# A Mamba-like block and a top-2 expert layer on one core: activations turned on TensorE and VectorE instead of by DMA transposes, and x loaded ahead of the constants

## The chip, the cores and the metric

The kernel runs on one core of one Trainium2 chip, in one launch. The metric is the device time of the launch in microseconds, taken as the median of several runs. Differences of some 0.2% and more can be told from no change.

## What is computed

x has 16 batches of 512 tokens with 256 features (8192 tokens). The reference, cut to what matters (`ln` is a layer norm without gain):

```python
# attention-like part: a diagonal state-space layer
h = ln(ln(x)) * g_in + b_in
x_ssm, gate = split(clip(h @ W_in.T, -5, 5))              # W_in: 768 x 256
y = scan over the tokens of state = state*decay + x_ssm*B*0.1, clipped, summed with C
x = x + ln(clip((y * tanh(gate)) @ W_out.T)) * g_out + b_out   # W_out: 256 x 384
# expert part
r = ln(x)
probs = softmax(r @ router.T)          # 8 experts
combine = top-2 of probs, as weights
for each expert e: h = r @ w1[e].T     # w1[e]: 1024 x 256 (gate half and up half)
                   out += combine[e] * ((h_up * silu(h_gate)) @ w2[e].T)   # w2[e]: 256 x 512
x = x + out
```

## The kernel before, in words

**Numbers.** TensorE multiplies f16 here. An f32 value is scaled and split into a high f16 half and a low f16 half (the rest), and a product is three matmuls: high x high, low x high, high x low. w_in, w1 and w2 are split so on the chip, and so are the normalized x and the normalized residual r.

**Batches.** Each of the 16 batches passes through these steps (names as in the table AT, line 79): load_x; stats_x (VectorE), root_x (GpSimd, a power of -0.5), norm_x (ScalarE writes xhat); high_x (ScalarE casts xhat to f16), low_x (VectorE subtracts); turn_x (SP, lines 442 to 447: four DMA transposes turn the two halves into xT, feature by token, and the next batch's wait until the projections of this one are done); project_0 to project_5 (TensorE, lines 1198 to 1212, 6 matmuls of 512 columns each, into two PSUM banks PG) with projected_0 to 5 (ScalarE, evicting); clip_in, scan, clip_gate, gated (VectorE); unproject_0 and 1 (TensorE, f32); clip_out, stats_out, root_out, norm_out, gain, residual; then stats_r, root_r, norm_r, turn_r (TensorE transposes of r, line 1175) and copy_r, router, logits, exponentials, choose, ranks, place: each token finds its two rows in a table `placed` in DRAM, sorted by expert. high_r and low_r write the halves of r into rbuf, in the 256 words of a row, all high halves and then all low ones; eight indirect DMAs of GpSimd (scatter_0 to 2) write rows with token number and combine weights to the table.

**Tiles.** 71 tiles of 256 table rows of one expert each are then worked through. load_tile (SP, lines 462 to 483) waits until the rows are placed, and turns a tile's rows with one DMA transpose into xt, fetches token numbers and combine weights into tb (waiting for the output adds of an earlier tile). A tile has three thirds: hidden(j, 0), hidden(j, 1) and combined(j - 1) on TensorE (24, 24 and 24 matmuls of 256 columns, lines 1233 to 1272); gates and y_high on ScalarE, products and y_low on VectorE, one or two thirds behind; two indirect DMAs of GpSimd add the 256 output rows to `out`.

**Passes.** The rows of batches 2, 4, ..., 14 and 15 complete a pass: list_tiles(b) then lists the tiles that are full. The last pass holds tiles 53 to 70; before it, pad rows are stored behind each expert's rows.

**Weights.** For each expert SP loads w1 and w2 to two pairs of staging buffers; ScalarE squares them (the sum sets a power of two as scale) and writes the high half, VectorE the low half.

**Order.** No engine chooses: every engine's instruction order is written out by a planner's table. `AT` gives each step of batch b the section AT[name] + 12 b of a grid; WEIGHTS_AT and WEIGHTS_EVERY do the same for the eight experts; TILES_IN_STEP says how many tiles share each stretch of 12 sections, from TILES_FROM on, and `third_at` spreads their thirds. All engines walk the same grid, each with its own order inside a section (the loops at lines 485, 565, 710, 1075 and 1277), ScalarE's and GpSimd's tile work one third behind TensorE's, VectorE's two. Engines meet by semaphores alone.

**Opening.** SP first issues w_in and nine small constants, the last of them bout, on one semaphore s_const; VectorE and TensorE wait for all of them (lines 777 and 1124). Then come bias matmuls, scaling factors of w_in, its high half wih and low half wil (line 830), and only then the statistics of batch 0.

## Time and profile before

| | |
|---|---|
| median of 3 runs | 992.97 us (991.82 to 993.13) |
| the profiled execution | 992.44 us, span on the core 990.6 us |
| TensorE busy, granted clock | 864.9 us, 0.953 |
| VectorE / ScalarE / GpSimd busy | 631.8 / 530.8 / 518.1 us |
| bytes moved by DMA | 105.14 MB |

The span runs from the first to the last instruction of the core. The profiled execution's own time is 1.8 us more than its span. Matmuls overlap, so that a row's mean duration is longer than the distance between two starts; the distances between starts say what TensorE can take.

### The profile page before, as it was taken

The page shows a single profiled execution, that of the slowest core. Times are in us where ns is not written, and L with a number is a line of the kernel's source. Part 1 is how long each engine was busy: PE and PEld are TensorE (multiplying, and loading weights), DVE is VectorE, ACT ScalarE, POOL GpSimd, SP SyncE. Part 2 cuts the span into 40 slices and gives each one's busy share as a digit, 9 for nine tenths or more (in the row PEclk, how much of TensorE's full clock was granted, in tenths as well). Part 3 has the DMA queues.
Part 4 walks back from the last instruction along what each step waited for, and adds up shares of the span by engine and source line. Part 5 has one row for each costly group of instructions (what it writes and reads, how often), then busy time and mean ns, then how long its engine had stood idle before and what let it go on. Part 6 is the DMA issues. An engine that isn't in the chain of part 4 may idle for free.

```text
span 990.6 us, 23587 instructions
## 1 busy us (share of the span) xinstructions
PE 864.9 (87%) x6711; PEld 694.1 (70%) x6711; DVE 631.8 (64%) x1669; ACT 530.8 (54%) x873; POOL 518.1 (52%) x454
## 2 busy tenths in 40 slices
PE   2467467669999999999999999999989997999994
PEld 2234244247788787878787777878878886888883
DVE  3476887878778778777678776775653542334441
ACT  1665756635756656565656656546444443444442
POOL 0112645536577675766677675655364562444333
PEclk9987778779999999999999999999999998999997
DMA  5565446346485664856565665655355566434530
GB/s 177 127 184 135 151 112 184 93 85 143 94 125 124 97 136 78 161 105 108 110 115 129 98 138 83 116 83 97 56 105 78 88 110 129 59 54 64 68 45 1
DMA packets 192728, 105.14 MB, mean 106 GB/s; under 512 B 138208, under 2 KB 186208, under 8 KB 192608
## 3 DMA queue, kind: packets, MB, share of 16 engines
q1 hardware_dynamic: 157568, 60.98, 27.6%
q0 software_dynamic: 35040, 42.63, 26.4%
q8 instruction: 67, 1.10, 0.5%
q14 instruction: 53, 0.43, 0.1%
HBM read 23.11 MB, written 46.88 MB: 71 GB/s over the span
## 4 chain that ended last, share of the span: by engine, by line
PE 48%; DVE 17%; POOL 9%; ACT 9%; issue 8%; DVEq 3%; DMA 2%; SPq 2%; ACTq 1%; POOLq 0%
PE PU L1161 9%; PE HB L1251 7%; PE HB L1252 7%; PE HB L1254 7%; PE HB L1266 4%; PE HB L1270 4%; PE HB L1268 4%; POOL out L560 3%; POOL rstd L541 3%; DVE xs L869 2%; DVE gate L875 2%; DVE stage L1044 2%; DVEq L1039 2%; DVE stats L762 2%; ACT r L604 2%
## 5 line engine op out<-in xcount | busy, mean ns | idle before, releaser
L560 POOL DMA_INDIRECT out<-stage,tb x142 | 231.7, 1632 | 235.9 <-ACT stage L692 188.0
L1251 PE MATMUL HB<-stage,w1h 128*128 128x256 f16 x1136 | 280.3, 274 | 6.7 <-DMA stage<-placed_rows 6.3
L1252 PE MATMUL HB<-stage,w1h 128*128 128x256 f16 x1136 | 280.4, 274 | 0.0
L1044 DVE SCALAR_TENSOR_TENSOR stage<-HB,up_scale,stage 128x512 f32<-128x512 f32 x142 | 106.5, 750 | 201.1 <-ACT stage L675 161.8
L1254 PE MATMUL HB<-stage,w1l 128*128 128x256 f16 x1136 | 217.7, 273 | 0.0
L531 POOL DMA_INDIRECT placed_rows<-rbuf,slot x128 | 167.7, 1310 | 74.8 <-DVE rbuf L1006 39.9
L683 ACT CAST stage<-stage 128x512 f16<-128x512 f32 x142 | 87.6, 617 | 203.3 <-DVE stage L1044 200.2
L541 POOL TENSOR_TENSOR rstd<-var,mhalf 128x4 f32<-128x4 f32 x48 | 76.2, 1588 | 146.6 <-DVE var L773 82.4
L675 ACT ACTIVATE stage<-HB,w_inv 128x512 f32<-128x512 f32 x142 | 97.4, 686 | 98.7 <-PE HB L1254 85.3
L1251 PEld LDWEIGHTS HB<-stage,w1h 128*128 x1136 | 112.5, 99 | 26.0 <-issue 8.6
L1252 PEld LDWEIGHTS HB<-stage,w1h 128*128 x1136 | 111.5, 98 | 17.9
L1254 PEld LDWEIGHTS HB<-stage,w1l 128*128 x1136 | 111.6, 98 | 13.2
L1051 DVE TENSOR_TENSOR stage<-stage,stage 128x512 f16<-128x512 f32 x142 | 97.7, 688 | 36.1 <-ACT stage L683 34.7
L1161 PE MATMUL PU<-wo,gate 128*128 128x256 f32 x384 | 99.9, 415 | 22.4 <-DVE gate L875 17.8
L1161 PEld LDWEIGHTS PU<-wo,gate 128*128 128x128 f32 x384 | 77.2, 208 | 38.2 <-DVE gate L875 20.1
L1208 PE MATMUL PG<-xT,wih 128*128 128x512 f16 x192 | 79.1, 412 | 22.9 <-ACT xs L664 18.2
L1266 PE MATMUL HB<-w2h,stage 128*128 x568 | 86.0, 274 | 2.7 <-DVE stage L1051 2.1
L1270 PE MATMUL HB<-w2l,stage 128*128 x568 | 86.0, 274 | 0.0
L1268 PE MATMUL HB<-w2h,stage 128*128 x568 | 85.7, 274 | 0.0
L1209 PE MATMUL PG<-xT,wih 128*128 128x512 f16 x192 | 78.8, 410 | 0.0
L1266 PEld LDWEIGHTS HB<-w2h,stage 128*128 128x128 f16 x568 | 55.0, 98 | 13.9 <-issue 3.8
L692 ACT ACTIVATE stage<-HB,out_scale 128x256 f32<-128x256 f32 x142 | 59.1, 467 | 7.7 <-PE HB L1270 7.7
(172 smaller groups left out, 1211.7 us busy)
## 6 DMA issues: line engine op xcount, KB each, us to landing
xb<-x SPq DMA_DIRECT2D x16, 512.0 KB, 5.1
stage<-w_t SPq DMA_DIRECT2D x8, 1024.0 KB, 6.0
xb<-bout POOLq DMA_DIRECT2D x16, 512.0 KB, 6.2
out<-xb SPq DMA_DIRECT2D x16, 512.0 KB, 3.6
stage<-w_t SPq DMA_DIRECT2D x8, 512.0 KB, 6.5
placed_rows<-pad_row SPq DMA_DIRECT2D x9, 266.0 KB, 5.1
out<-stage,tb POOLq DMA_INDIRECT x142, 3.9
placed_rows<-rbuf,slot POOLq DMA_INDIRECT x128
```

The costliest lines, as they stand in the source:

```text
L531: pool.indirect_dma_start(out=placed, out_offset=bass.IndirectOffsetOnAxis(ap=slot[par][:, k, c:c + 1], axis=0), in_=rbuf[par][:, c, :], i ...
L541: own[n].step(pool.tensor_tensor(rstd[:, n, :], var[:, n, :], mhalf[:], ALU.pow))
L560: pool.indirect_dma_start(out=out_rows, out_offset=bass.IndirectOffsetOnAxis(ap=tb_token[n][:, g, :], axis=0), in_=y_out[i][:, g, :], in_o ...
L1044: dve.scalar_tensor_tensor(out=act_tile[:, cs, :], in0=up_bank(j, h)[:, :].rearrange("p (k q) -> p k q", k=2), scalar=up_scale[:, bass.ds( ...
L1051: dve.tensor_tensor(ytl[j % 2][:, cs, :], act_tile[:, cs, :], yth[j % 2][:, cs, :], ALU.subtract).then_inc(s_yl, 1)
L1161: ins = pe.matmul(PU[:, (c % 2) * D:(c % 2 + 1) * D], gate[b % 2][:, k, c * P:(c + 1) * P], wo[:, k, :], start=(k == 0), stop=(k == NC - 1))
L1251: pe.matmul(out_ap, w1h[:, k, cols], xt[i][:, k, :], start=(k == 0), stop=False)
L1252: pe.matmul(out_ap, w1h[:, k, cols], xt[i][:, KD + k, :], start=False, stop=False)
L1254: ins = pe.matmul(out_ap, w1l[:, k, cols], xt[i][:, k, :], start=False, stop=(k == KD - 1))
L1266: pe.matmul(out_ap, yth[i][:, k, rows], w2_part(w2h, e)[:, k, :], start=(k == 0), stop=False)
L1268: pe.matmul(out_ap, ytl[i][:, k, rows], w2_part(w2h, e)[:, k, :], start=False, stop=False)
L1270: ins = pe.matmul(out_ap, yth[i][:, k, rows], w2_part(w2l, e)[:, k, :], start=False, stop=(k == KI - 1))
```

## The change

Three things are changed, and the planner's table with them.

1. *x is turned on TensorE.* xpair and the DMA transposes of x are gone. turn_x(b, k) transposes xhat in f32 into bank PG[k] (four transposes of 128x128 each); high_x(b, k) casts the bank to xT on ScalarE, low_x(b, k) subtracts on VectorE, reading the bank.
2. *The halves of r stand side by side in 32-bit words of the table.* high_r and low_r write every second f16. A tile's rows come in with four plain DMAs into xa (two buffers), each taking a quarter of the words to 32 partitions, in pieces of 256 bytes. rows_turned(j) (VectorE) transposes 128x512 words in 32x32 blocks into xt; the hidden-layer matmuls read every second f16 of it. The order of features that results is matched by a reordering of w1's rows outside the launch. The fetch of the combine weights has become a load of its own, later in SP's order.
3. *x is loaded first.* load_x(0) is SP's first DMA, then w_in; the constants have separate semaphores, the first load of weights moves ahead of the grid. Statistics, norm and turning of batch 0 (statistics also of batch 1) and the setup steps stand ahead of the grid in a new order; w_in times its gain goes to a buffer of its own.

The planner's numbers are new: a batch's steps, the weights every 6 sections instead of 7, tiles from section 85 instead of 78.

```diff
     AT = {
-        "load_x": 0, "stats_x": 5, "root_x": 7, "norm_x": 8, "high_x": 11, "low_x": 13, "turn_x": 14,
-        "project_0": 19, "bias": 22, "projected_0": 22, "project_1": 22, "projected_1": 23, "project_2": 23,
...
-        "exponentials": 41, "choose": 43, "ranks": 44, "low_r": 45, "place": 46, "scatter_0": 48,
-        "list_tiles": 49, "scatter_1": 52, "scatter_2": 53,
+        "load_x": 0, "stats_x": 8, "norm_x": 16, "root_x": 17, "turn_x_0": 17, "turn_x_1": 18, "high_x_0": 20,
+        "high_x_1": 20, "low_x_0": 21, "project_0": 22, "low_x_1": 22, "project_1": 23, "projected_0": 24,
+        "projected_1": 25, "project_2": 25, "project_3": 26, "project_4": 27, "projected_2": 27,
+        "projected_3": 28, "projected_4": 28, "project_5": 28, "clip_in": 29, "scan": 30, "clip_gate": 30,
+        "projected_5": 30, "gated": 31, "unproject_0": 32, "unproject_1": 33, "clip_out_0": 33, "bias": 33,
+        "clip_out_1": 36, "stats_out": 36, "norm_out": 38, "root_out": 38, "gain": 39, "residual": 40,
...
+        "choose": 50, "ranks": 51, "place": 53, "scatter_0": 54, "scatter_1": 54, "list_tiles": 56,
+        "scatter_2": 57,
     }
-    WEIGHTS_AT = {"load": 14, "squares": 19, "scale": 22, "low": 24}
-    WEIGHTS_EVERY = 7
-    TILES_IN_STEP = [0, 0, 0, 0, 0, 2, 3, 3, 4, 3, 4, 4, 3, 4, 4, 4, 7, 7, 19]
-    TILES_FROM = 18
+    WEIGHTS_AT = {"load": 27, "squares": 36, "scale": 39, "low": 41}
+    WEIGHTS_EVERY = 6
+    TILES_IN_STEP = [0, 0, 0, 2, 4, 2, 4, 2, 4, 4, 4, 4, 3, 4, 6, 9, 14, 4, 1]
+    TILES_FROM = 49
...
+        turn = max(3 * j - TURN_AHEAD, 0, min(t for t, at in third_at.items() if at >= earliest + 1))
+        turned_with.setdefault(turn, []).append(j)
+        load_from = max(load_from, third_at[3 * max(0, j - 3)], earliest)
+        load_order.append((load_from, 3 * j, "rows", j))
+        load_order.append((max(load_from, third_at[3 * max(0, j - 1)]), 3 * j + 6, "weights", j))
...
+            load_x(0)
+            for dst, given in ((wi[:, :, :], w_in_t.rearrange("(k p) n -> p k n", p=P)), (gin[:, :], g_in),
+                               (bin_[:, :], bias_in)):
+                sp.dma_start(dst, given).then_inc(s_wi, 16)
...
-            def turn_x(b):
-                sp.wait_ge(s_xlo, b + 1)
-                if b >= 1:
-                    sp.wait_ge(s_proj, 2 * NC * b)
-                for c in range(CT):
-                    sp.dma_start_transpose(xT[:, :, c * P:(c + 1) * P], xpair[:, c, :]).then_inc(s_xT, 16)
...
-                if j >= XB:
-                    sp.wait_ge(s_hid, 2 * (j - XB + 1))
+                if j >= XA:
+                    sp.wait_ge(s_turn, j - XA + 1)
                 at = sp.value_load(tile_row[0:1, j:j + 1], min_val=0, max_val=E * REGION)
-                sp.dma_start_transpose(xt[i], placed[bass.ds(at, TT), 0:D].bitcast(F16)).then_inc(s_xt[i], 16)
+                for q in range(QUADS):
+                    sp.dma_start(xa[i][q * B32:(q + 1) * B32, :, :, :].rearrange("t b k d -> t b (k d)"),
+                                 placed[bass.ds(at, TT), q * KD * B32:(q + 1) * KD * B32].bitcast(F32)
+                                 .rearrange("(b t) w -> t b w", t=B32)).then_inc(s_xa[i], 16)
...
+            def high_x(b, k):
+                act.wait_ge(s_xturn, KD * b + k + 1)
+                act.copy(xT[:, k, :], PG[k][:, :]).then_inc(s_xhi, 1)
...
+            def x_low(b, k):
+                dve.wait_ge(s_xhi, KD * b + k + 1)
+                dve.tensor_tensor(xT[:, KD + k, :], PG[k][:, :], xT[:, k, :], ALU.subtract).then_inc(s_xlo, 1)
...
+            def rows_turned(j):
+                dve.wait_ge(s_xa[j % XA], 16 * QUADS * (j // XA + 1))
+                if j == 0:
+                    dve.wait_ge(s_w1_l, E)
+                if j >= XB:
+                    dve.wait_ge(s_hid, 2 * (j - XB + 1))
+                dve.transpose(xt_words[j % XB].rearrange("p k (b t) -> p b k t", t=B32),
+                              xa[j % XA][:, :, :, :]).then_inc(s_turn, 1)
...
+                for t in thirds_in.get(at, ()):
+                    for j in turned_with.get(t, ()):
+                        rows_turned(j)
+                    if t >= 2:
+                        tile_third(*divmod(t - 2, 3))
...
+            def turn_x(b, k):
+                pe.wait_ge(s_xhat, CT * (b + 1))
+                if b >= 1:
+                    pe.wait_ge(s_projc, 2 * NC * b - 1 + k)
+                for c in range(CT):
+                    ins = pe.transpose(PG[k][:, c * P:(c + 1) * P], xhat[:, c, k * P:(k + 1) * P], ident[:])
+                ins.then_inc(s_xturn, 1)
...
-                            pe.matmul(out_ap, w1h[:, k, cols], xt[i][:, k, :], start=(k == 0), stop=False)
-                            pe.matmul(out_ap, w1h[:, k, cols], xt[i][:, KD + k, :], start=False, stop=False)
+                            pe.matmul(out_ap, w1h[:, k, cols], xt_halves[i][:, k, :, 0], start=(k == 0), stop=False)
+                            pe.matmul(out_ap, w1h[:, k, cols], xt_halves[i][:, k, :, 1], start=False, stop=False)
```

## Rows read from the trace of the kernel before

**Rows 1.** The page, section 1: busy us, share of span, instructions.

```profile
PE 864.9 (87%) x6711; PEld 694.1 (70%) x6711; DVE 631.8 (64%) x1669; ACT 530.8 (54%) x873; POOL 518.1 (52%) x454
```

**Rows 2.** Stretches: length, busy us of each engine, clock, DMA share, GB/s.

```profile
core 0: us, PE busy (x) PEld busy (x) DVE busy (x) ACT busy (x) POOL busy (x), PEclk, DMA share, GB/s
...
38.60:212.70 174.10, 113.08 (x539) 66.41 (x540) 133.75 (x353) 104.00 (x147) 68.54 (x68) 0.79 0.55 145
212.70:300.00 87.30, 84.63 (x638) 65.51 (x638) 71.65 (x206) 56.37 (x94) 55.70 (x50) 1.00 0.58 111
```

**Rows 3.** Timeline of TensorE around the first tile: start us, us, what.

```profile
210.28 2.83 PE L1161 MATMUL PU<-wo,gate 128*128 128x256 f32 x12 [0.95 <-DVE o L952]
212.95 0.27 PE L1251 MATMUL HB<-stage,w1h 128*128 128x256 f16 x1
213.06 0.27 PE L1252 MATMUL HB<-stage,w1h 128*128 128x256 f16 x1
```

**Rows 4.** Whom TensorE waited for, 212.7 to 976: us, times, longest.

```profile
PE HB L1251 <- DMA stage<-placed_rows: 6.3, 1, 6.3
PE PU L1161 <- DVE gate L875: 6.2, 7, 1.3
```

**Rows 5.** Timeline of the opening.

```profile
10.08 5.28 PE L1128 MATMUL PM<-bin,stage 128*128 128x1 f32 x24 [10.08 <-DMA bout<-bias_out]
...
15.46 1.28 DVE L803 TENSOR_SCALAR stage<-stage,gin 128x768 f32<-128x768 f32 x2 [1.74 <-PE PM L1128]
...
19.72 1.57 ACT L599 ACTIVATE wih<-stage,wi_scale 128x1536 f16<-128x1536 f32 x1 [1.31 <-DVE wi_scale L826]
21.41 1.82 DVE L830 SCALAR_TENSOR_TENSOR wil<-stage,wi_scale,wih 128x1536 f16<-128x1536 f32 x1 [1.72 <-ACT wih L599]
23.14 1.40 DVE L762 BATCH_NORM_STATS2 stats<-xb 128x6 f32<-128x256 f32 x4
...
26.94 2.07 ACT L604 ACTIVATE xhat<-xb,nmr,rstd 128x256 f32<-128x256 f32 x4 [5.65 <-POOL nmr L543]
...
31.37 5.24 SPq L447 DMA_TRANSPOSE xT<-xpair  x4
...
38.58 0.61 PE L1208 MATMUL PG<-xT,wih 128*128 128x512 f16 x1 [4.47 <-DMA xT<-xpair]
```

**Rows 6.** DMA issues: what, queue, KB each, median us from issue to landing.

```profile
xb<-x SPq DMA_DIRECT2D x16, 512.0 KB, 5.1
...
tb<-placed_rows SPq DMA_DIRECT2D x71, 9.0 KB, 1.9
...
stage<-w_in_t SPq DMA_DIRECT2D x1, 768.0 KB, 4.3
```

**Rows 7.** Timeline of TensorE: four transposes of r at either clock.

```profile
84.33 1.06 PE L1175 MATMUL PU<-ident,r 128*128 128x128 f32 x4
...
738.62 0.60 PE L1175 MATMUL PU<-ident,r 128*128 128x128 f32 x4
```

**Rows 8.** Groups of VectorE instructions: count, busy us, mean ns, idle before.

```profile
L1051 DVE TENSOR_TENSOR stage<-stage,stage 128x512 f16<-128x512 f32 x142 | 97.7, 688 | 36.1 <-ACT stage L683 34.7
L869 DVE TENSOR_TENSOR_SCAN xs<-dec,xs 128x512 f32<-128x512 f32 x48 | 55.3, 1208 | 4.8 <-DVE xs L856 4.8
...
L952 DVE TENSOR_SCALAR o<-PU 128x512 f32<-128x512 f32 x32 | 22.1, 689 | 24.8 <-PE PU L1161 24.3 <-issue 0.3
...
L942 DVE TENSOR_TENSOR xpair<-xhat,xpair 128x1024 f16<-128x1024 f32 x16 | 19.5, 1219 | 8.6 <-ACT xpair L635 8.6
...
L856 DVE TENSOR_SCALAR xs<-xs 128x1536 f32<-128x1536 f32 x16 | 15.4, 960 | 1.1 <-ACT xs L664 1.1
```

**Rows 9.** Whom SP's queue waited for, whole span.

```profile
SPq L481 <- DMA out<-stage,tb: 411.9, 63, 15.6
```

**Rows 10.** Timelines of SP and TensorE around tile 53.

```profile
812.95 8.76 SPq L459 DMA_DIRECT2D placed_rows<-pad_row  x8
...
829.88 0.39 PE L1251 MATMUL HB<-stage,w1h 128*128 128x256 f16 x1 [6.26 <-DMA stage<-placed_rows]
830.07 0.42 PE L1252 MATMUL HB<-stage,w1h 128*128 128x256 f16 x1
```

More of the change, by code:

```diff
@@ L488, in _ @@
                     load_w2(e)
+                for b in due("store", at):
+                    store_out(b)
                 for b in due("load_x", at):
                     load_x(b)
-                for b in due("turn_x", at):
-                    turn_x(b)
-                for b in due("store", at):
-                    store_out(b)
-                for j in load_after.get(at, ()):
-                    load_tile(j)
+                for load, j in load_after.get(at, ()):
+                    (load_tile if load == "rows" else load_weights)(j)
             for i in range(NX):
@@ L797, in _ @@
-            setup.step(dve.tensor_tensor(ssm_u[:, :, 0], w_eff[:], ssm_u[:, :, 0], ALU.is_gt))
-            setup.step(dve.tensor_tensor(ssm_t[:, :, 0], ssm_t[:, :, 0], ssm_u[:, :, 0], ALU.add))
-            setup.step(dve.tensor_reduce(viol[:], ssm_t[:].rearrange("p c d -> p (c d)"), AX_X, ALU.add))
-            dve.wait_ge(s_bias_mm, 1)
-            for k in range(KD):
-                setup.step(dve.tensor_scalar(wi[:, k, :], wi[:, k, :], gin[:, k:k + 1], None, ALU.mult))
-            assert setup.n == SETUP
@@ L1073, in tile_third @@
                     y_low(j, 1)
+            input_stats(0)
+            setup = Chain(dve, s_setup)
+            dve.wait_ge(s_wi, 48)
+            for k in range(KD):
+                dve.tensor_scalar(wig[:, k, :], wi[:, k, :], gin[:, k:k + 1], None, ALU.mult).then_inc(s_wi_gain, 1)
+            dve.wait_ge(s_ssm, 48)
+            setup.step(dve.tensor_scalar(ssm_t[:], alog[:], -5.0, 0.0, ALU.max, ALU.min))
+            setup.step(dve.tensor_tensor(ssm_v[:], bmat[:], cmat[:], ALU.mult))
+            setup.step(dve.tensor_reduce(wsum[:], ssm_v[:], AX_X, ALU.add))
@@ new lines, in _ @@
+            setup.step(dve.tensor_scalar(ssm_u[:], dec[:], 0.999, 0.999, ALU.mult, ALU.add))
+            setup.step(dve.tensor_tensor(ssm_u[:, :, 0], w_eff[:], ssm_u[:, :, 0], ALU.is_gt))
+            setup.step(dve.tensor_tensor(ssm_v[:, :, 0], ssm_v[:, :, 0], ssm_u[:, :, 0], ALU.add))
+            setup.step(dve.tensor_reduce(viol[:], ssm_v[:].rearrange("p c d -> p (c d)"), AX_X, ALU.add))
+            assert setup.n == SETUP
+            dve.wait_ge(s_wi_h, 1)
+            dve.scalar_tensor_tensor(out=wil[:], in0=wig, scalar=wi_scale[:].bitcast(F32), in1=wih[:],
+                                     op0=ALU.mult, op1=ALU.subtract).then_inc(s_wi_l, 1)
@@ L1275, in expert @@
                 return pe.value_load(tile_e[0:1, j:j + 1], min_val=0, max_val=E - 1)
+            pe.wait_ge(s_pool0, 18)
+            pe.wait_ge(s_wi_sq, 1)
+            pe.matmul(m_square[:, 0:1], onesf[:], wi_square[:], start=True, stop=True).then_inc(s_wi_sum, 1)
+            turn_x(0, 0)
+            turn_x(0, 1)
+            pe.wait_ge(s_wi, 48)
+            for j in range(2 * NC):
+                for k in range(KD):
+                    ins = pe.matmul(m_bias[:, j:j + 1], wi[:, k, j * P:(j + 1) * P], bin_[:, k:k + 1],
+                                    start=(k == 0), stop=(k == KD - 1))
+            ins.then_inc(s_bias_mm, 1)
+            pe.wait_ge(s_setup, SETUP)
+            pe.wait_ge(s_biascopy, 1)
+            pe.matmul(m_viol, onesf[:], viol[:], start=True, stop=True).then_inc(s_ready, 1)
             for at in GRID:
```

359 lines of the change are left out of this document (179 added, 180 removed), and 3 rows, old and new, of the table AT.

## The prediction

> **What bounds the kernel now.** I read the page's busy line first [rows 1]: TensorE is busy 87% of the 990.6 us span, VectorE 64%, no other engine more. The stretches [rows 2] split this. From the first projection (38.6) to the first expert tile (212.7) TensorE is busy 113 of 174 us, VectorE 134, and TensorE's granted clock is 0.79. In the next 87 us TensorE is busy 85, at clock 1.00. The matmuls of a tile start 0.108 us apart there [rows 3]; a tile has 72 of them, 7.75 us, and 71 tiles are 551 us. Who TensorE waited for between 212.7 and 976 [rows 4] is 12.5 us in the two rows shown and 22 with the six smaller ones; 6.3 of it is one wait, for the transposed rows of tile 53. So the kernel is a start of 213 us that TensorE does not bound, 763 us in which its own queue binds, and 15 us of tail. What counts is when the first tile starts, how much work TensorE's queue holds after that, and how much it idles there.
>
> **The opening.** Now every setup step waits for the last of ten loads (bout): the bias matmuls start at 10.08 and last 5.3, wih comes at 19.7, wil at 21.4, the statistics of batch 0 at 23.1, xhat at 26.9, and its four DMA transposes run from 31.4 on, until the first projection at 38.6 [rows 5]. After the change x(0) goes out first, w_in second. They landed in 5.1 (median) and 4.3 us [rows 6]; together between 5.7 and 10, I take x at 6.0 and w_in at 7.5. From the statistics to xhat's start it is 3.8 us as before: 9.8. VectorE does statistics (2.0, to 8.0) and gains (1.28, to 9.3); ScalarE squares w_in (as wih, 1.6, and 0.2 for the sum, to 11.2) and writes xhat (2.1, to 13.3). TensorE then turns x, twice four transposes of 1.06 at the low clock [rows 7], to 15.4; the bias matmuls (5.3, to 20.7) and the one of viol (0.6) follow in its queue. Beside these run wih (1.6), two copies of a bank (0.6 each), eleven small setup steps (0.2 each), wil (1.8) and two subtractions, each priced as a clip that reads a bank, 0.69 [rows 8]; they end near 19.3. First projection at 21.3, bounds 19.3 to 25: **17.3 us earlier**.
>
> **To the first tile.** In front of it the new order puts on VectorE, beyond what stood there: a second output clip (0.69), the output statistics of batch 4 (2.0), a low half of r (1.22, as that of x), and the first turn of a tile's words (0.69, below), 4.6 us; x_low costs 1.38 from two banks instead of 1.22, six times, 1.0; and flag, w_out and first weight-scale steps now follow the first projection, 2.3. VectorE was busy 77% of that start [rows 2]; 7.9 us of work are 7.9 to 10.3 of time, I take **9**. The first tile then starts at 212.9 - 17.3 + 9 = 204.6. Two projections of batch 5 (12 matmuls of 512 columns, 0.216 each, 2.6 us) now stand ahead of it, **-2.6** behind it. The weights' steps are unchanged in size, but their last low halves come right ahead of the first tile instead of 24 us before: that cover is gone, and what it would cost is rival 4.
>
> **TensorE's added work.** 8 transposes of 128x128 f32 a batch. The same kind takes 0.60 for four at the full clock, 0.11 apart [rows 7]; 0.88 a batch. Six batches lie in the start, where TensorE idles; ten behind it, **+8.8**. The results pass through the two projection banks: turn_x(b, 1) waits for the last projection's eviction, project(b, 0) for ScalarE's copies and VectorE's subtractions, 2.5 us. Between them lie four sections of the grid, over a tile of other matmuls, so 0; without that cover 2.5 x 10.
>
> **VectorE's added work.** 71 transposes of 128x512 words in 32x32 blocks. No row shows one. A clip of 1536 words takes 0.96, so 512 hardly less than 0.32; a scan of 512 takes 1.21; nearest is the two-input operation on 512, 0.69 [rows 8]: 49 us in all. Each stands one third before its tile and ahead of the previous tile's first products, two thirds (5.2 us) before TensorE needs it. VectorE is busy 72 of 87 us from 212.7 on and gets about 6 more; I charge **+2** for collisions.
>
> **DMA.** The 64 and 71 transposing transfers leave SP's queue (1.3 us each to issue [rows 5]); a tile's rows come in four plain ones. A load of 256 short rows lands in 1.9 us, of 512 KB in 5.1 [rows 6], and a pad store takes 1.1 to issue [rows 10]: the four are there 4 to 9.5 us after the first starts. Load j waits for turn j-2, 15.5 us before turn j. So 0. Combine weights are fetched later than rows, so SP no longer stands for the adds, 412 us in all [rows 9]; TensorE was not waiting for that and gains nothing. store_out ahead of load_x changes no reader; POOL's queue holds the same work. The halves of r are written two halves apart, on engines that need over 1 ns an element already (x_low's 1024 in 1.22 us [rows 8]): 0.
>
> **The gap at tile 53.** TensorE waits 6.26 us until 829.88, and the next 14 matmuls start 0.21 apart instead of 0.11 [rows 10]: 6.3 + 1.5 = 7.8 us. The cause is the chain from the ranks of batch 15 over eight scatters and eight pad stores (8.76 us of issue) to the load; 6.7 tiles (52 us) stand beside it. The new order has 8.3 tiles (65 us) there; the chain gains some 4 for four issues and the turn. 13 against 6.3 + 4: **-7.8**.
>
> **Sum:** -17.3 + 9 - 2.6 + 8.8 + 2 - 7.8 = -7.9. The profiled execution took 992.44 (span 990.6), so 984.5; the median of the runs shown is 0.5 above it, 992.97: **985.0**.
>
> **A rule weighed.** Twelve f32 matmuls of 256 columns take 2.67 us, 0.22 each, an f16 one 0.11 [rows 3]: twice the bytes of a moving row, twice the time. The hidden-layer matmuls will read every second f16, so the bytes spanned double too. No row shows whether span or element count sets the rate; that is rival 2. The Trainium skill, SBUF — State Buffer, section Door 1, says that a stride of up to eight bf16 elements is free, since a 16-byte line is still hit twice; by it the sum stays -7.9. No run here shows it yet.
>
> **Rivals.**
> 1. *The turn gets onto TensorE's path (slower).* VectorE takes its queue in order, and products and low halves of every tile stand behind the turn. If its 0.69 us is paid in full by each of the 53 tiles that share VectorE with the batches, it is +36.6 instead of +2: 1020. It turns the sign from 0.2 us a tile. For: VectorE is busy 82% from 212.7 to 300 [rows 2]. Against: TensorE's waits for VectorE are small there [rows 4]. Chance 0.10.
> 2. *The halved read.* 48 of a tile's 72 matmuls double: 48 x 0.108 x 71 = 368 us, 1353. Chance 0.06.
> 3. *The start shortens more.* Batches 1 to 4 also lose four queued transfers of 1.3 us and their landing between one projection and the next. If that is on the start's path, 3 us a batch go as well, -12: 973. Against: TensorE waited for xT once, at 38.6 [rows 5]. Chance 0.16.
> 4. *The opening's gain is eaten.* The weights, or VectorE's backlog, hold the first tile at 212: 992 to 994, so the change does not do what its third part says. Chance 0.09.
> 5. *Rows land late.* If a tile's four loads take 1 us longer than their 15.5, VectorE stops on them in its queue and each tile pays it, 71: 1056. Against: the 9.5 us above. Chance 0.03. The Trainium skill, DMA: Bandwidth & Descriptors, section Specifications, puts the line rate at transfers of 512 B and more; a row piece here is 256 B. The 1.9 us load above agrees that short rows pay by the row.
>
> The forecast itself, 974 to 991: 0.56.
>
> **How the numbers follow.** A measurement of this kernel tells 0.2%, 2 us, from no change. Faster: nearly all of the forecast, all of rival 3, edges of 1 and 4, 0.74. Same 0.07. Slower 0.19: rivals 1, 2, 5, part of 4. The range, 966 to 1004, takes in rival 3, the bounds of the opening and half of rival 1's price.
>
> **What would show it.** First projection near 21, first tile near 205; x's transposes 0.11 apart once tiles run; VectorE's turn between 0.32 and 1.21; the hidden-layer matmuls of the last tiles still 0.108 apart (0.216: rival 2); no 6 us wait before tile 53; TensorE's waits behind the first tile some 17 us. I am wrong if TensorE waits for VectorE's turn, or if the first tile is not before 210.

## The result, and the profile after the change

The changed kernel takes **989.86 us** (median of 16 runs, 986.83 to 992.99) against 993.41 (16 runs) for the kernel before, run beside it: ratio 0.9967, 95% interval 0.9954 to 0.9980. That is 3.3 us faster by the ratio (3.6 between the medians), where 8 were forecast. A second time it was 989.37 against 992.62, ratio 0.9974 (0.9960 to 0.9987). The profiled execution took 990.1 us, its span is 988.3.

The page's busy line of the changed kernel, which answers to [rows 1]:

```profile
PE 891.7 (90%) x6839; PEld 708.5 (72%) x6839; DVE 671.3 (68%) x1756; ACT 536.9 (54%) x889; POOL 517.1 (52%) x454
```

TensorE has 128 instructions more, as counted, and is busy 26.8 us longer, in a span that is 2.3 us shorter. Its stretches, cut at its own first projection and first tile, answer to [rows 2]:

```profile
core 0: us, PE busy (x) PEld busy (x) DVE busy (x) ACT busy (x) POOL busy (x), PEclk, DMA share, GB/s
20.00:190.70 170.70, 118.99 (x617) 75.35 (x617) 139.11 (x363) 111.44 (x158) 69.63 (x69) 0.82 0.46 131
190.70:300.00 109.30, 101.90 (x742) 78.91 (x743) 86.85 (x250) 66.19 (x114) 64.57 (x60) 0.95 0.41 87
...
400.00:600.00 200.00, 200.00 (x1576) 160.82 (x1574) 152.56 (x429) 120.47 (x208) 124.55 (x107) 1.00 0.50 98
```

The opening, TensorE's timeline (start us, us, what; in brackets the idle time before it and what ended it), which answers to [rows 5]:

```profile
10.44 0.56 PE L1317 MATMUL HB<-wi_square,onesf 128*128 128x1 f32 x2 [10.44 <-ACT wih L724]
12.31 1.97 PE L1233 MATMUL PG<-ident,xhat 128*128 128x128 f32 x8 [1.32 <-ACT xhat L619]
14.07 5.12 PE L1323 MATMUL PM<-bin,stage 128*128 128x1 f32 x24
19.53 0.55 PE L1328 MATMUL PM<-viol,onesf 128*128 128x1 f32 x2 [0.35 <-ACT pbias L733]
19.95 0.59 PE L1246 MATMUL PG<-xT,wih 128*128 128x512 f16 x1
```

x's transposes stand at 12.3, the 24 bias matmuls follow and bound the rest. The first tile, all engines, which answers to [rows 3]:

```profile
188.72 1.29 DVE L916 TENSOR_TENSOR rbuf<-r,rbuf 128x1024 f16<-128x1024 f32 x1
...
189.91 0.70 DVE L1014 STREAM_TRANSPOSE stage<-xa 128x512 f32<-128x512 f32 x1
...
190.75 0.28 PE L1289 MATMUL HB<-stage,w1h 128*128 128x256 f16 x1 [3.12 <-DVE stage L1014]
```

It starts at 190.75, 14 us ahead of the forecast, after 3.1 us of standing for VectorE's turn, which stands in its queue behind the low half of r. Whom TensorE waited for from then to 976 (us, times, longest) answers to [rows 4]:

```profile
PE PU L1205 <- ACT r L619: 11.3, 5, 3.0
PE HB L1289 <- DVE stage L1014: 4.8, 2, 3.1
PE HB L1304 <- DVE stage L1030: 2.0, 1, 2.0
PE HB L1289 <- DVE stage L1023: 1.9, 1, 1.9
```

The 6.3 us for tile 53's rows [rows 4, 10] are gone, but the transposes of r (L1205) wait 11.3 us for ScalarE. VectorE's groups (count, busy us, mean ns, idle before) answer to [rows 8]:

```profile
L1014 DVE STREAM_TRANSPOSE stage<-xa 128x512 f32<-128x512 f32 x71 | 50.0, 704 | 8.7 <-DMA xa<-placed_rows 8.7
L912 DVE TENSOR_TENSOR xT<-PG,xT 128x512 f16<-128x512 f32 x32 | 21.7, 679 | 0.0
L916 DVE TENSOR_TENSOR rbuf<-r,rbuf 128x1024 f16<-128x1024 f32 x16 | 21.1, 1317 | 0.0
```

A turn takes 0.704 us (0.69 was taken), 71 of them 50.0. For SP [rows 9] the waits for the adds have fallen from 411.9 to 23.7 us (L503, the loads of the combine weights); it now stands for the turns that free its row buffers:

```profile
SPq L493 <- DVE stage L1014: 362.1, 60, 14.5
...
SPq L503 <- DMA out<-stage,tb: 23.7, 5, 8.8
```

**Where the time went.** The whole stretch from the first tile to the end of the last matmul, TensorE alone (length, busy time, records, clock, DMA share, GB/s); first the kernel before, then the changed one:

```profile
212.95:979.41 766.46, 744.14 (x6126) 0.99 0.56 97
```

```profile
190.75:974.90 784.15, 764.84 (x6187) 0.99 0.48 89
```

| stretch, us | before | after | forecast change | measured |
|---|---|---|---|---|
| to the first projection | 38.58 | 19.95 | -17.3 | -18.6 |
| from there to the first tile | 174.37 | 170.80 | +9 | -3.6 |
| first tile to the last matmul's end | 766.46 | 784.15 | +0.4 (-2.6 +8.8 +2 -7.8) | +17.7 |
| rest | 11.2 | 13.4 | 0 | +2.2 |
| span | 990.6 | 988.3 | -7.9 | -2.3 |

The two middle rows were forecast 12.6 us too long and 17.3 too short. They nearly cancelled, and by that luck the total came within 5 us of the measured median (985.0 against 989.86) although two of its terms did not. Behind the first tile TensorE is busy 20.7 us longer and idle 3.0 less. The records there are 61 more: 80 transposes of x less three projections (18 matmuls) are 62, and one record is missing. It is 18 matmuls and not 12, since not two but three projections of batch 5 now stand ahead of it.

### The profile page after: what moved, and what is told of

Its sections match the earlier page's. It is cut to its first block, busy times and chain, and to the rows that moved or that the text cites. A ratio compares the mean times of both kernels' runs of the same rounds, so it can differ in the third digit from the quotient of the medians.

```text
span 988.3 us, 24870 instructions
## 1 busy us (share of the span) xinstructions
PE 891.7 (90%) x6839; PEld 708.5 (72%) x6839; DVE 671.3 (68%) x1756; ACT 536.9 (54%) x889; POOL 517.1 (52%) x454
## 4 chain that ended last, share of the span: by engine, by line
PE 68%; DVE 11%; ACT 7%; POOL 5%; issue 4%; DMA 2%; DVEq 1%; ACTq 1%; SPq 0%; POOLq 0%
PE HB L1289 11%; PE HB L1292 11%; PE HB L1290 11%; PE PU L1191 7%; PE HB L1304 5%; PE HB L1306 5%; PE HB L1308 5%; POOL rstd L562 3%; PE PM L1214 2%; DVE stats L790 2%; PE PG L1246 2%; PE PG L1249 2%; PE PG L1247 2%; ACT r L619 2%; ACT o L619 1%
## 5 line engine op out<-in xcount | busy, mean ns | idle before, releaser
L583 POOL DMA_INDIRECT out<-stage,tb x142 | 226.5, 1595 | 254.6 <-ACT stage L705 164.2
L1289 PE MATMUL HB<-stage,w1h 128*128 128x256 f16 x1136 | 287.2, 276 | 7.1 <-DVE stage L1014 4.8
L1290 PE MATMUL HB<-stage,w1h 128*128 128x256 f16 x1136 | 286.9, 276 | 0.0
L1292 PE MATMUL HB<-stage,w1l 128*128 128x256 f16 x1136 | 221.9, 276 | 0.0
L562 POOL TENSOR_TENSOR rstd<-var,mhalf 128x4 f32<-128x4 f32 x48 | 79.5, 1657 | 155.6 <-DVE var L930 78.0
L1289 PEld LDWEIGHTS HB<-stage,w1h 128*128 x1136 | 110.3, 97 | 32.7 <-issue 8.9
L1290 PEld LDWEIGHTS HB<-stage,w1h 128*128 x1136 | 109.8, 97 | 24.1
L1292 PEld LDWEIGHTS HB<-stage,w1l 128*128 x1136 | 109.4, 96 | 20.4
L1246 PE MATMUL PG<-xT,wih 128*128 128x512 f16 x192 | 77.2, 402 | 24.2 <-ACT xs L677 24.2
L1247 PE MATMUL PG<-xT,wih 128*128 128x512 f16 x192 | 77.1, 401 | 0.0
L1308 PEld LDWEIGHTS HB<-w2l,stage 128*128 128x128 f16 x568 | 56.2, 99 | 7.0
```

Source lines behind the costliest of these rows:

```text
L562: own[n].step(pool.tensor_tensor(rstd[:, n, :], var[:, n, :], mhalf[:], ALU.pow))
L583: pool.indirect_dma_start(out=out_rows, out_offset=bass.IndirectOffsetOnAxis(ap=tb_token[n][:, g, :], axis=0), in_=y_out[i][:, g, :], in_o ...
L1289: pe.matmul(out_ap, w1h[:, k, cols], xt_halves[i][:, k, :, 0], start=(k == 0), stop=False)
L1290: pe.matmul(out_ap, w1h[:, k, cols], xt_halves[i][:, k, :, 1], start=False, stop=False)
L1292: ins = pe.matmul(out_ap, w1l[:, k, cols], xt_halves[i][:, k, :, 0], start=False, stop=(k == KD - 1))
L1308: ins = pe.matmul(out_ap, yth[i][:, k, rows], w2_part(w2l, e)[:, k, :], start=False, stop=(k == KI - 1))
```

## The experiments

Each was timed beside the kernel before on the same chip. Differences under 3 us between kernels that were not timed side by side mean little; the four kernels of experiments 8 to 11 were timed side by side for that reason.

**1. Read without the step** (a_dense). The changed kernel, with the hidden-layer matmuls reading contiguous f16 of the same turned words, so each takes other elements than the reference's.

```
-        xt_halves = [v.bitcast(F16).rearrange("p k (t h) -> p k t h", h=2) for v in xt_words]
+        xt_halves = [v.bitcast(F16).rearrange("p k (h t) -> p k t h", h=2) for v in xt_words]
```

> The changed kernel, but each hidden-layer matmul reads 256 f16 values that lie side by side instead of every second one (so the expert products are of mixed halves and the output is not the reference's). Theory 1: the read with a step of two costs TensorE the 0.0052 us a matmul by which the starts in its last tiles are wider than before (0.1137 against 0.1085); 48 x 71 of them, 17.8 us, all on its path: 972 us, and 0.108 between starts again. Rival: the wider spacing comes from something else (VectorE's transposes, plain row loads in SBUF's way): spacing stays 0.1137 and the time stays at 990.

Measured 979.64, ratio 0.9874 (0.9850 to 0.9899): 10.2 us under the changed kernel. The hidden-layer matmuls on TensorE's timeline, first the changed kernel, then this one:

```profile
900.08 0.28 PE L1289 MATMUL HB<-stage,w1h 128*128 128x256 f16 x1
900.19 0.28 PE L1290 MATMUL HB<-stage,w1h 128*128 128x256 f16 x1
...
900.75 0.28 PE L1289 MATMUL HB<-stage,w1h 128*128 128x256 f16 x1
```

```profile
900.09 0.27 PE L1289 MATMUL HB<-stage,w1h 128*128 128x256 f16 x1
...
900.53 0.38 PE L1292 MATMUL HB<-stage,w1l 128*128 128x256 f16 x2
...
900.75 0.27 PE L1289 MATMUL HB<-stage,w1h 128*128 128x256 f16 x1
```

Rows given to 0.01 us hardly show it over six matmuls. A stretch in which TensorE never idles does. The changed kernel's line for 400 to 600 us stands above, with 1576 records; this is the same stretch without the step, TensorE alone:

```profile
400.00:600.00 200.00, 200.00 (x1605) 1.00 0.51 99
```

29 matmuls more in the same 200 us, 1.8%. From the first tile to the last matmul TensorE is busy 754.2 us where the changed kernel has 764.8:

```profile
190.97:965.45 774.48, 754.16 (x6187) 0.98 0.48 90
```

So the step costs 10.7 us of queue. The expectation had 17.8, from the spacing in one stretch, and so 972: its mechanism held and its size did not. What follows: some 10 of part 2's microseconds are the read (9.2 by the two ratios).

**2. and 3. The kernel before with a stepped read, every second and every fourth f16** (b_step2, b_step4). The tile's transposed rows are read with a step, at their old place; each matmul takes other elements.

```
+        xt_read = [stage[i][:, n, I2 // 2:I2].bitcast(F16).rearrange("p (k t h) -> p k t h", k=KD, h=2)
+                   for i in range(2) for n in range(2)]
...
-  pe.matmul(out_ap, w1h[:, k, cols], xt[i][:, k, :], start=(k == 0), stop=False)
+  pe.matmul(out_ap, w1h[:, k, cols], xt_read[i][:, k, :, 0], start=(k == 0), stop=False)
```

In the other the view is `"p (t h) -> p t h"` with `h=4`, read as `xt_read[i][:, :, k]`.

> The kernel before, but its hidden-layer matmuls read every second f16 value of the same tile (mixed halves, output not the reference's). Theory 1: the same step costs the same here, without any of the change's other parts: 993.4 + 17.8 = 1011 us, spacing 0.1137. Rival: 993, spacing 0.1085.

> The kernel before, hidden-layer matmuls reading every fourth f16 value (output not the reference's). If the cost of a step grows with the bytes spanned, it is three times that of a step of two: 993 + 53 = 1047 us. If it is a fixed price for any step that is not one, 1011. If a step within 16 bytes is free, 993.

Every second: 1000.4, ratio 1.0080 (1.0059 to 1.0101), +7.9 us. Every fourth: 1366.11, ratio 1.376 (1.3734 to 1.3786), +374 us. TensorE from first tile to last matmul with the step of two, against 744.14 above:

```profile
212.56:986.38 773.82, 755.43 (x6126) 1.00 0.55 97
```

+11.3 us of busy time for 48 x 71 = 3408 matmuls, 3.3 ns each on 108, and 3.9 less idle time: the same cost as in experiment 1, found from the other side (1011 was expected, from the same 17.8). With the step of four their starts lie 0.21 apart:

```profile
901.39 0.39 PE L1253 MATMUL HB<-stage,w1h 128*128 128x256 f16 x1
901.60 0.41 PE L1254 MATMUL HB<-stage,w1h 128*128 128x256 f16 x1
```

3408 x 0.108 = 368, which is nearly all of the +374; all three guesses of the expectation missed. So neither of the two cases of the prediction (free, or doubled) holds for two: it costs 3%, and four doubles. Three was not run. The Trainium skill, SBUF — State Buffer, section Door 1, has strides of up to eight bf16 free; for TensorE's moving f16 operand these runs show otherwise, and the measurement decides.

**4. Part 2 undone** (c_undo_rows). Planar halves, the tiles' rows by transposing DMA into the stage buffers, no turn on VectorE; opening, x on TensorE and the new table kept.

```
-                    for j in turned_with.get(t, ()):
-                        rows_turned(j)
...
-                for q in range(QUADS):
...
+                sp.dma_start_transpose(xt[i], placed[bass.ds(at, TT), 0:D].bitcast(F16)).then_inc(s_xt[i], 16)
```

> The changed kernel with its second part undone: halves of r one after the other in the table, a tile's rows turned by one DMA transpose into xt, hidden-layer matmuls reading values side by side, no transposes on VectorE; x still turned on TensorE, x first, the new table of sections. Theory 1: the 17.8 us of the stepped read go, and the rest of the part is off the path: 970 to 973 us. Rival: VectorE's 50 us of transposes also held TensorE up, so more than 20 us go: below 968. Other rival: the DMA transposes of tiles cost what the plain loads saved, and it stays above 980.

Measured **973.9**, ratio 0.9808 (0.9791 to 0.9825), and 974.06 the second time: 1.9% faster than before and 15 to 16 us faster than the changed kernel. Its first tile is at 187.94 after 0.17 us of waiting. TensorE behind it:

```profile
187.94:958.89 770.95, 749.41 (x6187) 0.99 0.52 91
```

That is 5.3 us busier than the kernel before. The prediction's terms give 8.8 for the transposes less 3 x 1.3 for the projections moved ahead, 4.9. So the gain of this change lies in its first and third parts and the order; part 2 takes most of it away.

The expectation's 970 to 973 was nearly met, but on the too large price of the read: 979.64 - 973.9 = 5.7 us of part 2 are something else (experiments 1 and 4, timed side by side). The two traces place them. The first tile stands 3.0 us later with part 2 (190.97 against 187.94), where TensorE waits 3.13 us for VectorE's turn and not 0.17 for a DMA. Behind it TensorE is busy 4.8 us longer with the same matmuls and idle 1.2 less. Its granted clock falls behind such waits, here in experiment 1:

```profile
267.77 0.28 PE L1289 MATMUL HB<-stage,w1h 128*128 128x256 f16 x1 [2.05 <-DVE stage L1014]
267.88 0.27 PE L1290 MATMUL HB<-stage,w1h 128*128 128x256 f16 x1
...
269.76 0.42 PE L1289 MATMUL HB<-stage,w1h 128*128 128x256 f16 x1
269.97 0.42 PE L1290 MATMUL HB<-stage,w1h 128*128 128x256 f16 x1
```

From 240 to 280 us the clock is 0.96 there and 1.00 in experiment 4, where the longest wait is 0.44 us. The time missing to a clock of 1.00, summed over ten stretches from the first tile on, is 13.2 us against 8.8: an estimate from rounded clocks, and 4.4 us of the 4.8. It holds lower stretches behind other waits too, as for r at 699.

**5. The old table** (d_old_table). The new mechanisms with the due times, steps and per-engine orders of before.

```
-    WEIGHTS_AT = {"load": 27, "squares": 36, "scale": 39, "low": 41}
-    WEIGHTS_EVERY = 6
+    WEIGHTS_AT = {"load": 14, "squares": 19, "scale": 22, "low": 24}
+    WEIGHTS_EVERY = 7
```

> The changed kernel with its new mechanisms (x turned on TensorE, words turned by VectorE, x loaded first) but with the due times, weight steps, tile steps and per-engine orders of the kernel before. Theory A (the loads and the transposes bring the start's gain, the order of the work little): the first tile near 193, the whole within 3 us of the changed kernel's 990. Theory B (the earlier first tile comes from the new table, which puts more of the batches' work behind it): the first tile at 197 or later, near the 204.6 that was predicted or beyond, and the whole at 996 to 1005.

Measured 999.62, ratio 1.0065 (1.0046 to 1.0084), 9.8 us over the changed kernel. First projection at 23.25, first tile at 202.83. Theory B: the mechanisms alone, in the old order, are slower than the kernel before; the new order is worth 12.1 us at the first tile, 3.3 of them in the opening and 8.8 behind it.

**6. x's transposes twice** (f_xturn_twice).

```
+                    for n in range(2):
                         for c in range(CT):
                             ins = pe.transpose(PG[k][:, c * P:(c + 1) * P], xhat[:, c, k * P:(k + 1) * P], ident[:])
```

> The changed kernel with each of x's transposes on TensorE done twice (the second writes the same values again). Theory A (the prediction's term: TensorE's own queue binds behind the first tile, ten batches at 0.88 us): +8 to +10 us, the first tile less than 1 us later. Theory B (TensorE's idle time behind the first tile takes them in): 0 to +3 us. Theory C (they are on the start's path too, at the low clock): +12 or more, with the first tile 3 us or more later.

Measured 987.81, ratio 0.9940 (0.9916 to 0.9963): no cost in sum. The first projection came 1.8 us later (21.73), but the first tile at 187.74, 3.0 us earlier, and TensorE was busy 5.1 us longer behind it.

**7. The same on the version with part 2 undone** (i_undo_xturn_twice).

> The version with part 2 undone (973.9 us, first tile 187.94), with each of x's transposes on TensorE done twice. In the changed kernel this moved the median by -2 us and the first tile by -3.0 us, where the prediction's term would have given +8.8. Theory A (that was real: the extra transposes lengthen TensorE's queue by 8.8 us behind the first tile, and a higher granted clock in the start and behind it gives it back): 971 to 976 again, the first tile 1 us or more earlier and the mean clock behind it higher. Theory B (chance, the term of 8.8 us holds): 980 to 984, the first tile unchanged.

Measured 978.37, ratio 0.9850 (0.9803 to 0.9898), +4.5 us, with the first tile 3.2 earlier and 7.2 us more of busy time. The interval left it open, so both pairs were run again on one chip.

**8. to 11. Both pairs on one chip** (n_after_again, o_xturn_twice_again, p_undo_again, q_undo_xturn_twice_again): the changed kernel, the same with the transposes twice, the version without part 2, and that with the transposes twice.

> The changed kernel itself, unchanged, once more on one chip with the three below, since differences under 3 us between kernels of different calls cannot be trusted: by its first measurement 0.9967 of before, 990; if the single offset between calls is what made three different edits come out at 0.994, it comes out at 986 to 988 here.

> The changed kernel with x's transposes done twice, beside the changed kernel on the same chip. Theory A (3 us are given back at the start by a higher clock, the queue behind is 5 to 9 us longer): 2 to 6 us above the changed kernel. Theory B (free or better, as across calls): 0 to 3 us below it. Theory C (the term of the prediction as it stands): 8 to 10 us above it.

> The version with part 2 undone, beside the changed kernel on the same chip: 14 to 17 us below it, with its first tile 2 to 4 us earlier.

> The version with part 2 undone and x's transposes done twice, beside the one before it: 2 to 6 us above it by theory A (its profile: first tile 3 us earlier, 6 us more behind it), 0 to 3 us below by theory B, 8 to 10 above by theory C.

Measured 989.37 (ratio 0.9974), 988.36 (0.9959), 974.06 (0.9809) and 974.16 (0.9812). Doubling costs -1.0 and +0.1 us: nothing. The first tile is earlier by 5.1 (191.46 to 186.36) and by 5.5 us (188.25 to 182.71); what follows it is longer by 4.6 and 6.3. So both halves of theory A show, an earlier start and a longer queue, but its sum of 2 to 6 us does not: they cancel, and the total is near theory B's. TensorE's timeline of the opening, with the transposes once and twice:

```profile
12.39 1.97 PE L1219 MATMUL PG<-ident,xhat 128*128 128x128 f32 x8 [1.32 <-ACT xhat L616]
14.15 5.12 PE L1309 MATMUL PM<-bin,stage 128*128 128x1 f32 x24
```

```profile
12.43 3.67 PE L1220 MATMUL PG<-ident,xhat 128*128 128x128 f32 x16 [1.31 <-ACT xhat L616]
15.89 2.99 PE L1310 MATMUL PM<-bin,stage 128*128 128x1 f32 x24
```

The 24 bias matmuls behind the longer work take 2.99 us instead of 5.12 (3.04 in o_xturn_twice_again). In experiments 6 and 7 they took 5.12 behind the same longer work, and the first tile was 3.0 and 3.2 us earlier all the same, so the shorter bias matmuls are not what brings all of it. What the four profiles have in common is the granted clock from 20 to 60 us: 0.96, 0.96, 0.92 and 0.92, where it is 0.87 with the transposes once. That the clock brings the earlier tile is argued from this, and no run isolates it. Between first projection and first tile the waits for r and gate also fall, on the same two kernels (once, twice):

```profile
PE PU L1191 <- ACT r L616: 7.3, 4, 2.7
PE PU L1177 <- DVE gate L842: 4.6, 5, 2.6
```

```profile
PE PU L1191 <- ACT r L616: 3.5, 4, 2.2
PE PU L1177 <- DVE gate L842: 1.9, 1, 1.9
```

**12. x loaded late** (g_late_x). The changed kernel with x(0) and x(1) behind the constants, and VectorE waiting for the last of these.

```
-            load_x(0)
...
-            load_x(1)
...
+            load_x(0)
+            load_x(1)
...
+            dve.wait_ge(s_const, 64)
```

> The changed kernel with x(0) and x(1) loaded behind the constants as in the kernel before, and VectorE waiting for the last constant before its first statistics. Theory A (VectorE's work, which begins with x's statistics, holds the first tile, so the opening counts one to one): first projection and first tile both 5 to 13 us later, and the whole longer by the same 5 to 13 us. Theory B (the weights or TensorE's low-clock work hold the first tile): the first projection 5 to 13 us later, the first tile less than 3 us, the whole less than 3 us.

Measured 997.23, ratio 1.0035 (1.0022 to 1.0047), +7.4 us. First projection 8.0 us later, first tile 9.8. Theory A: within the 3 us of such comparisons the opening passes to the end one to one.

**13. x by transposing DMA too** (h_opening_only), from the version of experiment 4.

```
+                for c in range(CT):
+                    sp.dma_start_transpose(xT[:, :, c * P:(c + 1) * P], xpair[:, c, :]).then_inc(s_xT, 16)
...
-                for c in range(CT):
-                    ins = pe.transpose(PG[k][:, c * P:(c + 1) * P], xhat[:, c, k * P:(k + 1) * P], ident[:])
```

> The changed kernel with only its third part and its table left: planar halves in the sorted table, the tiles' rows turned by DMA, and x turned by DMA transposes as well. Stands against the version in which x is turned on TensorE and the tiles' rows by DMA (973.9 us, first tile 187.9). Theory A (x's transposes cost TensorE 8.8 us behind the first tile and save about 7 us once, in the opening): the first tile 5 to 8 us later, the whole 971 to 975. Theory B (rival 3 of the prediction: the queued transfers are on the start's path at every batch): the first tile 12 to 22 us later, the whole 978 to 988.

Measured 997.88, ratio 1.0046 (1.0029 to 1.0064): 24 us slower than experiment 4, beyond theory B. First projection at 24.2 (+4.2), first tile at 200.94 (+13.0), and 14.5 us more between first tile and last matmul, although TensorE has 79 records less there (the profiled execution took 1001.6, 3.8 above the median). Two of its waits, from 213 on and from 24.2 to 200.9:

```profile
PE PU L1199 <- ACT r L628: 25.3, 11, 4.7
```

```profile
PE PG L1232 <- DMA xT<-xpair: 7.2, 1, 7.2
```

The first is 12.5 us in experiment 4. Only one of the start's waits is for the DMA itself; most of it stands elsewhere (gate 11.0 where experiment 4 has 4.4, r 13.8 where it has 7.3). x's due times in this run were chosen by hand, and an order made for them could do better: so the 24 us may hold the price of that order, and are read as the most that x on TensorE is worth here.

**14. More turning on VectorE** (e_turn_twice).

```
+                dve.transpose(spare[:].rearrange("p k (b t) -> p b k t", t=B32), xa[j % XA][:, 0:3, :, :])
                 dve.transpose(xt_words[j % XB].rearrange("p k (b t) -> p b k t", t=B32),
                               xa[j % XA][:, :, :, :]).then_inc(s_turn, 1)
```

> The changed kernel with three of the eight blocks of each tile's words turned once more by VectorE into a spare buffer, ahead of the turn itself: 71 more instructions of some 0.28 us, 20 us of VectorE's time. Theory A (the prediction's +2 for 71 turns of 0.69 us, so VectorE's turn is nearly free): 0 to +2 us. Theory B (rival 1: its time gets onto TensorE's path in the tiles that share VectorE with the batches): +10 to +15 us. Theory C (it counts in the start alone, where VectorE is busy 81%): +0.3 to +3 us, and all of it in the first tile's start.

Measured 987.2, ratio 0.9942 (0.9923 to 0.9961): no cost. VectorE is busy 689.4 us instead of 671.3, the first tile at 191.44. Rival 1's price falls: another 0.26 us of VectorE a tile costs nothing, so its time as such is hidden. What the turn's place costs is another matter (experiments 4 and 17).

**15. The stepped writes undone too** (k_dense_both), on experiment 1.

```
-        r_halves = [rbuf[i][:, :, 0:D].bitcast(F16).rearrange("p c (d h) -> p c d h", h=2) for i in range(2)]
+        r_pair = [rbuf[i][:, :, 0:D].bitcast(F16) for i in range(2)]
```

> The version that reads the turned words without a step (979.6 us), with the two halves of r written side by side in planes as well, so that only VectorE's turn and the four plain loads per tile are left of part 2 (the words then hold other halves than the reference's). Stands between that version and the one with part 2 undone (973.9). Theory A (the stepped writes of ScalarE and VectorE, 0.3 and 0.1 us dearer for each, cost little): 978 to 980, first tile within 1 us of 191.0. Theory B (they carry the start's 3 us and the longer waits): 974 to 976, first tile near 188.

Measured 980.06, ratio 0.9854 (0.9820 to 0.9887), first tile 191.02: no cost of the stepped writes shows.

**16. r's transposes a step later** (l_later_r), on experiment 4.

```
-        "stats_r": 40, "norm_r": 41, "turn_r_0": 41, "root_r": 41, "turn_r_1": 42, "copy_r_0": 42,
-        "copy_r_1": 43, "router": 44, "store": 46, "exponentials": 46, "logits": 46, "high_r": 47, "low_r": 49,
+        "stats_r": 40, "norm_r": 41, "turn_r_0": 42, "root_r": 41, "turn_r_1": 43, "copy_r_0": 43,
+        "copy_r_1": 44, "router": 45, "store": 46, "exponentials": 46, "logits": 46, "high_r": 47, "low_r": 49,
```

> The version with part 2 undone (973.9 us), with TensorE's transposes of r and their copies due one step of the order later, since the longest waits behind the first tile are those of this transpose for ScalarE's r (9.9 us in 4). Theory A (these waits cost their length and the clock that falls behind them): 964 to 971, the waits for r under 3 us. Theory B (another wait takes their place, as copies and router come later and the choice of experts behind them): 972 to 978.

Measured 988.44, ratio 0.9972 (0.9952 to 0.9992): 14.5 us slower, a miss of both theories. The waits for r behind the first tile did fall (from 12.5 to 2.6 us) and the stretch behind the first tile became 3.7 us shorter, but the first tile went from 187.94 to 207.16. TensorE's queue reaches the weights' sums before ScalarE has squared them (start, 20 to 207):

```profile
PE HB L1243 <- ACT w2l L627: 25.6, 7, 5.2
```

It is 9.1 in experiment 4. Five due times moved by one step, of two transposes, their two copies and the router, put the first tile 19 us later.

**17. The first turn of each section ahead of the batch work** (m_turn_first), on VectorE's queue of the changed kernel.

```
+                if at in thirds_in:
+                    for j in turned_with.get(thirds_in[at][0], ()):
+                        rows_turned(j)
                 for b in due("low_x_0", at):
```

> The changed kernel with the first turn of each section moved on VectorE's queue from behind that section's batch work to ahead of it. Now the first tile waits 3.1 us for its turn, which stands behind an output clip, statistics and a low half of r in that queue. Theory A (the turn's place in the queue, not its 0.7 us, makes the difference of 5.7 us that is left between the dense-read version and the one with part 2 undone): the first tile at 187.5 to 188.5, TensorE's wait for the turn (4.8 us now) under 1 us, the whole 984 to 988. Theory B (VectorE now stands for the rows' landing with the batches' work behind it): waits of VectorE for xa well over the 8.7 us of now, TensorE's waits for r longer, the whole 990 or more.

Measured 986.97, ratio 0.9941 (0.9925 to 0.9958), against 0.9967 and 0.9974 for the changed kernel. The first tile came at 189.68, 1.1 us earlier, and the wait for the turn fell from 4.8 to 2.0 us. But a wait of 3.3 us for the low half of x (L912), now behind the turn in VectorE's queue, is new, and from the first tile to the last matmul it takes 785.50 us where the changed kernel took 784.15. The gain of some 3 us is not shown: its interval overlaps the first of the two, the kernels were not timed side by side, and experiment 14, which only adds work, came out at 0.9942. Theory A in part: moving the turn shortens the wait for it and makes another.

## Why the prediction was wrong in size

The sign, the range and the opening were right, but a gain of 8 us was forecast and 3 to 4 were measured, and the total is as near as it is only because two misses of 12.6 and 17.3 us cancelled. The two failed steps are the start's VectorE work as a cost and the stepped read at nothing. By its own steps:

- **The opening.** -17.3 forecast, -18.6 measured. The bias matmuls end at 19.2 where 20.7 stood, as x's transposes ended at 14.3 and not 15.4. Experiment 12 shows that such a gain passes to the end.
- **To the first tile: a failed step.** It took VectorE's added 7.9 us for 9 of time. VectorE is in fact busy 139.1 us there against 133.8, but its idle time fell from 40.6 to 31.6: the stretch is held by waits between engines, and these depend on the order. Whom TensorE waited for, before (38.6 to 212.9) and after (20 to 190.7):

```profile
PE PG L1208 <- ACT xs L664: 17.7, 5, 6.4
PE HB L1219 <- ACT w2l L615: 13.6, 5, 10.5
PE PU L1161 <- DVE gate L875: 11.6, 4, 6.9
...
PE PU L1161 <- DVE o L952: 4.6, 5, 0.9
...
PE PM L1184 <- ACT r_t L651: 3.4, 4, 1.2
```

```profile
PE PG L1246 <- ACT xs L677: 24.2, 4, 6.6
PE HB L1257 <- ACT w2l L630: 9.1, 4, 2.3
...
PE PU L1191 <- DVE gate L845: 4.6, 5, 2.6
```

  The waits for gate fall by 7.0, for the weights' squares by 4.5, for o by 3.4 and for ScalarE's copies of r (r_t, over all its lines) by 4.9; for xs they rise by 6.5. TensorE's busy time grows by 5.7 and its idle time falls by 9.3. The prediction called the weights' steps unchanged, and so they are in size; their place is not. Experiments 5 (+8.8 us in this stretch) and 16 (+19) show that the order sets it. Rival 3 had a shorter start at 0.16, by queued transfers; experiment 13, with its hand-made order, allows it 13 us at the most, 4.2 of them in the opening.
- **The projections ahead.** -2.6 forecast; three went ahead, -3.9.
- **TensorE's transposes.** +8.8 forecast. As a length of queue the term holds: experiment 4 has 5.3 us more busy time where 4.9 were due, and doubling them adds 5.1 to 9.2 us of busy time in four pairs. As a cost of the kernel it does not: twice they cost nothing (experiments 8 to 11), as the busier TensorE has its first tile 3 to 5.5 us earlier. The prediction priced the six batches of the start at nothing; their doubling brings about as much as that of the ten behind it costs.
- **The stepped read: the failed step that took the gain.** Named in the prediction as a question with two answers, free or doubled, and costed at 0. It costs 10.7 to 11.3 us of TensorE's queue (experiments 1 and 2), 10 of the time. The bounds, 0 and 368, held the truth, but the sum took one end of them. The rule that it weighed, twice the bytes and twice the time, does not hold for bytes spanned: every second f16 spans as many bytes as f32 and costs 3%.
- **VectorE's turn.** 0.704 us against 0.69. More of VectorE's time costs nothing (experiment 14), so the +2 for collisions does not show as such; but TensorE does wait for the turn, 4.8 us in two waits, which the prediction had named as a sign that it is wrong. What stays of part 2 beside the read is 5.7 us: a first tile 3.0 us later behind the wait for its turn, and 4.8 us more busy time, most of it by the estimate a lower granted clock, less 1.2 of idle time (experiment 4; the profiled spans differ by 6.5). An order that avoids these waits was not found (17).
- **DMA.** 0 forecast. VectorE stood for a tile's rows once, 8.7 us, and no tile pays the 1 us of rival 5, which falls. The Trainium skill, DMA: Bandwidth & Descriptors, section Specifications, puts the line rate at transfers of 512 B and more; the pieces of 256 B here did not hold TensorE, and no run tells what they cost against longer ones.
- **Tile 53.** -7.8 forecast. That wait is gone, yet TensorE's idle time behind the first tile fell by 3.0 only, since r's transposes wait 11.3 us instead of 5.8 and the turn for 4.8, 3.1 of it ahead of the first tile.
- **The tail.** 0 forecast, +2.2 measured. The last matmuls end 4.5 us earlier, but the last two adds to out start only at 978.1, after 1.99 us of waiting for the landing of an earlier add, and at 979.9, where they stood at 981.1, behind ScalarE's last result, and at 982.9.

The account of the changed kernel's span: -18.6 -3.6 (start) -3.9 +8.8 +11 (read) +4.8 (the rest of the busy time; experiment 1 has as much over 4) -3.0 (idle) +2.2 (tail) = -2.3.

## What to carry to other kernels

A new access pattern of a bounding engine's operand is a price to be measured, also where the count of elements is the same: three per cent on 3408 matmuls took back 10 of the 19 us that the change has without its second part. In a stretch that no engine fills, added work is not added time; ask which wait ends last there, and treat an order of the work as a part of the change with a price of its own. And of a change in three parts, undo each by itself: here the version without part 2, at 973.9, is the one to keep.

## What the runs showed of the hardware that was not expected

- TensorE's moving f16 operand of 256 columns: every second element costs 3.3 ns on 108 (+3%), every fourth doubles the matmul (0.21 us).
- More work on TensorE went with a higher clock behind it. With eight more transposes ahead of the 24 bias matmuls (1.7 us) these took 2.99 and 3.04 us in two profiles, at the rate of the higher of the clock's two levels, and 5.12 in two others, as with the transposes once. The column of the granted clock reads 1.00 up to 20 us in all of them, so the durations tell it and not the column. From 20 to 60 us the column reads 0.87 with the transposes once and 0.92 or 0.96 twice.
- A wait of TensorE was paid a second time in its clock: soon behind 2.05 us of standing for a turn the hidden-layer matmuls started 0.21 apart instead of 0.11, from 268.2 to 271.7 us (experiment 1, shown at 4; granted clock 0.84 from 265 to 270 and 0.82 from 270 to 275).
- f16 written with a step of two costs VectorE 1.317 us for 1024 elements where the planar write of x's low halves takes 1.219 [rows 8]. It stayed off the path (experiment 15).
